# FFN bias moved from TensorE to GpSimd, one buffer for the squares, other first loads, diagonals on VectorE

## The edit

- The FFN bias row, halved, is kept as 128 equal rows in f32 (brow). POOL computes xb = xr + brow for a tile at the start of the period before it is tile a, and the first FFN's residual add on DVE reads xb in place of xr. After the second FFN's last residual add, POOL adds brow to xr (one period later), and the store waits for that. The four bias matmuls of a tile are gone.
- The squares of both 64-token chunks are written to one buffer o2, and ssq_out sums them with 16 matmuls of 128 columns of weights in place of 32 of 64.
- The big weights are laid out by partition on the host, the POOL queue issues all five loads one behind the other, and wg no longer serves as a staging buffer (dg does). x of tile 0 is loaded before the others.
- The 48 diagonals dg are made on DVE, behind the statistics of tile 0, and not on POOL.
- There is one more period, in which POOL adds the bias of the last tile.

```diff
-    m["wqT"] = np.ascontiguousarray(g["L0_attn_Wq"][perm].T)
+    m["wqT"] = by_partition(g["L0_attn_Wq"][perm].T)
...
-        brow32 = sb("brow32", [1, C], F32)
-        brow = sb("brow", [1, C], BF16)
-        ones = sb("ones", [1, 128], BF16)
+        brow = sb("brow", [128, C], F32)
+        xb = sb("xb", [128, C], F32)
...
-        stage = [xr[i][:, :] for i in range(XB)] + [wg[:, i * 2048:(i + 1) * 2048].bitcast(F32) for i in range(2)]
+        stage = [xb[:, :]] + [xr[i][:, :] for i in range(1, XB)] + [dg[:, i * 2048:(i + 1) * 2048].bitcast(F32) for i in range(2)]
...
             def token_major(kind, n, act_T, w, nh):
                 b = open_group(kind, n)
-                if kind[0] == "f":
-                    e.matmul(out=D[b][:, :], lhsT=ones[:, :], rhs=brow[:, nh * 512:(nh + 1) * 512], start=True, stop=False)
...
             def ssq_out(s):
-                for c in range(2):
-                    for b in range(8):
-                        out = SB[c * 64:(c + 1) * 64, 384 + 2 * b:386 + 2 * b]
-                        e.matmul(out=out, lhsT=q2[s % 2][:, b, c * 64:(c + 1) * 64], rhs=sel2[:, :],
-                                 start=True, stop=False)
-                        i = e.matmul(out=out, lhsT=o2[c][:, b * 64:(b + 1) * 64], rhs=sel2[:, :],
-                                     start=False, stop=True)
+                for b in range(8):
+                    out = SB[:, 384 + 2 * b:386 + 2 * b]
+                    e.matmul(out=out, lhsT=q2[s % 2][:, b, :], rhs=sel2[:, :], start=True, stop=False)
+                    i = e.matmul(out=out, lhsT=o2[:, b, :], rhs=sel2[:, :], start=False, stop=True)
...
+            def first_residual(kind, n, nh):      # DVE; reads xb, writes xr
+                b = bank_of(kind, n)
+                half = slice(nh * 512, (nh + 1) * 512)
+                e.wait_ge(s_dfull[b], nth(kind, n) + 1)
+                e.tensor_tensor(out=xr[n % XB][:, half], in0=xb[:, half], in1=D[b][:, :],
+                                op=Alu.add).then_inc(s_dfree[b], 1)
...
+                if p == -1:                       # DVE, behind the statistics of tile 0
+                    for t in range(48):
+                        e.tensor_scalar(out=dg[:, t * 128:(t + 1) * 128], in0=ident[:, :], scalar1=cw[:, t:t + 1],
+                                        scalar2=None, op0=Alu.mult)
+                    e.drain().then_inc(s_dg, 1)
...
-                e.activation(out=o2[c][:, :], in_=O[c][:, :], func=Act.Square).then_inc(s_o2, 1)
+                e.activation(out=o2[:, :, c * 64:(c + 1) * 64], in_=O[c][:, :], func=Act.Square).then_inc(s_o2, 1)
...
+            for name, dst, done in [("wbgT", wbg, ldkv), ("wkvT", wkv, ldkv), ("wqT", wq, ldq), ("wgT", wg, ldg),
+                                    ("wpT", wp, ldp)]:
+                e.dma_start(out=dst[:, :], in_=dr[name][:, :]).then_inc(done, 16)
             e.wait_ge(ldc, 16 * NLDC)
-            for t in range(48):
-                e.tensor_scalar(out=dg[:, t * 128:(t + 1) * 128], in0=ident[:, :], scalar1=cw[:, t:t + 1], scalar2=None,
-                                op0=Alu.mult)
-            e.drain().then_inc(s_dg, 1)
-            e.wait_ge(s_wf, 16)
...
             e.wait_ge(ldm, 16 * 6)
             e.wait_ge(s_init, 1)
+            e.wait_ge(s_wf, 16)
...
+            def add_bias_in(n):
+                e.wait_ge(ldx[n % XB], 16 * (n // XB + 1))
+                e.wait_ge(s_x1, upto(n - 1))
+                e.tensor_tensor(out=xb[:, :], in0=xr[n % XB][:, :], in1=brow[:, :], op=Alu.add).then_inc(s_xb, 1)
...
             for p in PERIODS:                     # POOL
                 a, n1, q, s, w = p, p + 1, p - 1, p - 2, p - 3
+                if live(n1) and n1 > 0:
+                    add_bias_in(n1)
+                if live(w - 1):
+                    e.wait_ge(s_x3, upto(w - 1))
+                    e.tensor_tensor(out=xr[(w - 1) % XB][:, :], in0=xr[(w - 1) % XB][:, :], in1=brow[:, :],
+                                    op=Alu.add).then_inc(s_xo, 1)
                 if live(s):
                     e.wait_ge(s_S32, 2 * s + 1)
...
                 if live(n1):
                     rstd("1", n1)
+                if n1 == 0:
+                    e.wait_ge(ldb, 16)
+                    e.tensor_scalar(out=brow[:, :], in0=brow[:, :], scalar1=0.5, scalar2=None, op0=Alu.mult)
+                    e.drain()
+                    add_bias_in(0)
...
             for n in range(NT):                   # SP
-                e.wait_ge(s_x3, n + 1)
+                e.wait_ge(s_xo, n + 1)
                 e.dma_start(out=out_d[n * TL:(n + 1) * TL, :], in_=xr[n % XB][:, :]).then_inc(stored[n % XB], 16)
```

More of the change, by code:

```diff
@@ L57, in host_constants, with by_partition @@
     return m
+def by_partition(w):
+    return np.ascontiguousarray(w.reshape(8, 128, -1).transpose(1, 0, 2).reshape(128, -1))
 def host_layout(inputs, core):
@@ L64, in host_layout @@
     m["x"] = np.ascontiguousarray(g["L0_attn_x"][core])
-    m["wqT"] = np.ascontiguousarray(g["L0_attn_Wq"][perm].T)
[L66 to L70, removed]
+    m["wqT"] = by_partition(g["L0_attn_Wq"][perm].T)
+    m["wgT"] = by_partition(g["L0_attn_Wgate"][perm].T)
+    m["wpT"] = by_partition(g["L0_attn_Wproj"].T[perm])
+    m["wkvT"] = by_partition(np.concatenate([g["L0_attn_Wk"], g["L0_attn_Wv"]], axis=0).T)
+    m["wbgT"] = by_partition(np.concatenate([g["L0_attn_Wgk"][KV_RP], g["L0_attn_Wbeta"][KV_RP]], axis=0).T)
     row = np.concatenate([g["L0_attn_dt_bias"][KV_RP], g["L0_attn_b_beta"][KV_RP], g["L0_attn_A_log"][KV_RP]])
     m["bgrow"] = np.ascontiguousarray(np.tile(row[None, :], (128, 1)))
-    m["ffn_b"] = np.ascontiguousarray(g["L0_ffn_b"][None, :])
+    m["ffn_b"] = np.ascontiguousarray(np.tile(g["L0_ffn_b"][None, :], (128, 1)))
     m["ffn_WT"] = np.ascontiguousarray(g["L0_ffn_W"].T)
@@ L93, in din @@
         dr[name] = nc.dram_tensor(name, shape, dtype, kind="ExternalInput").ap()
-    for n, s in [("x", [T, C]), ("wqT", [C, C]), ("wgT", [C, C]), ("wpT", [C, C]), ("wkvT", [C, 512]),
-                 ("wbgT", [C, 8]), ("bgrow", [128, 12]), ("ffn_b", [1, C]), ("ffn_WT", [C, C]),
+    for n, s in [("x", [T, C]), ("wqT", [128, 8 * C]), ("wgT", [128, 8 * C]), ("wpT", [128, 8 * C]),
+                 ("wkvT", [128, 8 * 512]), ("wbgT", [128, 64]), ("bgrow", [128, 12]), ("ffn_b", [128, C]), ("ffn_WT", [C, C]),
                  ("lora_downT", [100, 4]), ("down_aux", [100, C]), ("lora_upT", [4, 50]), ("up_auxT", [50, C]),
@@ L196, in build_program @@
         Sdec = sb("Sdec", [128, 2, 64], F32)
-        o2 = [sb(f"o2_{i}", [128, 512], BF16) for i in range(2)]
+        o2 = sb("o2", [128, 8, 128], BF16)
         tg = sb("tg", [128, 8, 128], BF16)
@@ L201, in build_program @@
         og = sb("og", [128, 8, 128], BF16)
-        ldlora, ldkv, ldq, ldg, ldp, ldc, ldm = [
-            sem(n) for n in ("ldlora", "ldkv", "ldq", "ldg", "ldp", "ldc", "ldm")]
+        ldlora, ldkv, ldq, ldg, ldp, ldc, ldm, ldb = [
+            sem(n) for n in ("ldlora", "ldkv", "ldq", "ldg", "ldp", "ldc", "ldm", "ldb")]
         ldwf = [sem(f"ldwf{i}") for i in range(8)]
@@ L207, in build_program @@
         stored = [sem(f"stored{i}") for i in range(XB)]
-        s_init, s_negA, s_lt, s_ltps, s_wf, s_dwps, s_dg, s_bias = [
-            sem(n) for n in ("s_init", "s_negA", "s_lt", "s_ltps", "s_wf", "s_dwps", "s_dg", "s_bias")]
+        s_init, s_negA, s_lt, s_ltps, s_wf, s_dwps, s_dg, s_xb, s_xo = [
+            sem(n) for n in ("s_init", "s_negA", "s_lt", "s_ltps", "s_wf", "s_dwps", "s_dg", "s_xb", "s_xo")]
         s_mv = {k: sem("s_mv" + k) for k in "123"}
@@ L216, in build_program @@
         s_dfree = [sem("s_dfree0"), sem("s_dfree1")]
-        s_x1, s_x2, s_x3 = [sem(n) for n in ("s_x1", "s_x2", "s_x3")]
+        s_x1, s_x3 = [sem(n) for n in ("s_x1", "s_x3")]
         s_bg, s_z, s_zact, s_gk, s_R, s_beta = [sem(n) for n in ("s_bg", "s_z", "s_zact", "s_gk", "s_R", "s_beta")]
@@ L235, in live @@
             return 0 <= n < NT
-        PERIODS = range(-1, NT + 3)
+        PERIODS = range(-1, NT + 4)
         DENSE = [("kv", 0), ("q0", 0), ("wp0", -3), ("ckv", 0), ("wp1", -3), ("q1", 0), ("cq0", 0), ("f10", 1),
@@ L255, in build_program @@
         lt3, lt5 = qt[0][0:4, :, :], qt[1][0:50, :, :]
-        NLDC = 6
+        NLDC = 5
         WFB = [D[0], D[1], O[0], O[1]] * 4
-        stage = [xr[i][:, :] for i in range(XB)] + [wg[:, i * 2048:(i + 1) * 2048].bitcast(F32) for i in range(2)]
+        stage = [xb[:, :]] + [xr[i][:, :] for i in range(1, XB)] + [dg[:, i * 2048:(i + 1) * 2048].bitcast(F32) for i in range(2)]
         def rp(ap):
@@ L300, in token_major @@
                                  rhs=w[:, cb * C + nh * 512: cb * C + (nh + 1) * 512],
-                                 start=(cb == 0 and kind[0] != "f"), stop=(cb == 7))
+                                 start=(cb == 0), stop=(cb == 7))
                 i.then_inc(s_dfull[b], 1)
@@ L605, in dve_program @@
```

(38 more changed lines are left out.)

## The program it belongs to

```python
def ffn(h):                      # h: (8, 8192, 1024)
    delta_W = up_aux @ (lora_up @ (lora_down @ down_aux))
    return h @ W.T + b + h @ delta_W.T
def attn(h):
    q, k, v = (short_conv(h @ Wq.T), short_conv(h @ Wk.T), short_conv(h @ Wv.T))   # 4 taps
    g = silu(h @ Wgate.T)        # beta = sigmoid, gk = -exp(A)*softplus, each per head
    # per token: S = S*exp(gk); S += beta*k*(v - k.S); o = q.S / 8   (q, k l2-normed)
    o = o * rsqrt(mean(o*o) + 1e-5) * rms_w       # over the 64 features of a head
    return (o * g) @ Wproj.T
x = x + 0.5 * ffn(layernorm(x))
x = x + attn(layernorm(x))
x = x + 0.5 * ffn(layernorm(x))
```

## Baseline

| | before |
|---|---|
| time, median of 3 (lowest to highest) | 2396.71 us (2393.84 to 2397.34) |
| the profiled execution, its own time | 2395.75 us |
| its span (slowest of 8 cores) | 2394.2 us |
| spans of the 8 cores | 2381.2 to 2394.2 us |
| PE busy | 2249.7 us, 94% |
| DVE busy | 1357.6 us, 57% |
| ACT busy | 1157.1 us, 48% |
| POOL busy | 1260.6 us, 53% |
| granted TensorE clock, mean | 0.989 to 0.994 of full speed by core |

### One profiled run, no edit

The page is one execution under the profiler, slowest core; times in us unless marked ns, Lnnn a source line. Parts: engine busy times, 40 slices in busy tenths (PEclk is TensorE's granted clock), DMA queues, the critical chain, the costliest instruction groups (busy, mean ns, idle before and its releaser), DMA issues.

```text
span 2394.2 us, 91341 instructions; the slowest of 8 cores (2381.2 to 2394.2 us)
## 1 busy us (share of the span) xinstructions
PE 2249.7 (94%) x34324; PEld 1578.6 (66%) x34324; DVE 1357.6 (57%) x2972; ACT 1157.1 (48%) x2114; POOL 1260.6 (53%) x3004
## 2 busy tenths in 40 slices
PE   1389999999999999999999999999999999999996
PEld 0277677667667776766766776667677667767762
DVE  2045656565665656556565665556556565665653
ACT  0155455454555545455554545555455555555541
POOL 5155555555555555555555555655555565555551
PEclk9999999999999999999999999999999999999998
DMA  8400011001101100110110011011011101101000
GB/s 184 71 2 20 20 38 38 32 25 38 38 20 38 38 29 29 38 38 20 37 38 29 29 38 37 21 38 38 20 38 38 37 20 38 38 20 38 29 20 27
DMA packets 27166, 85.03 MB, mean 36 GB/s; under 512 B 5083, under 2 KB 6107, under 8 KB 26738
## 3 DMA queue, kind: packets, MB, share of 16 engines
q1 hardware_dynamic: 21170, 71.52, 8.4%
q0 software_dynamic: 5568, 7.67, 2.2%
HBM read 53.28 MB, written 33.55 MB: 36 GB/s over the span
## 4 chain that ended last, share of the span: by engine, by line
PE 77%; issue 7%; DVE 6%; ACT 5%; ACTq 2%; POOL 2%; DMA 0%; DVEq 0%; POOLq 0%; SPq 0%
PE D L299 25%; PE D L308 21%; PE D L317 6%; PE TR L324 4%; PE D L297 3%; DVE qt L691 3%; PE PP L373 2%; PE PP L388 2%; ACT hT L797 2%; PE O L425 2%; PE PP L377 2%; DVE gate L645 2%; PE SB L448 1%; ACTq L905 1%; PE SB L417 1%
## 5 line engine op out<-in xcount | busy, mean ns | idle before, releaser
L299 PE MATMUL D<-wf,hT 128*128 128x512 bf16 x2048 | 493.1, 384 | 0.0
L792 ACT ACTIVATE hb<-xr,rs 128x1024 bf16<-128x1024 f32 x192 | 238.3, 1241 | 285.6 <-POOL rs L947 285.3
L640 DVE TENSOR_TENSOR xr<-xr,D 128x512 f32<-128x512 f32 x384 | 260.7, 679 | 179.1 <-PE D L299 178.9
L299 PEld LDWEIGHTS D<-wf,hT 128*128 128x128 bf16 x2048 | 180.8, 98 | 244.5 <-issue 66.1
L308 PE MATMUL D<-hT,wg 128*128 128x128 bf16 x4096 | 249.6, 219 | 22.8 <-DVE gate L645 22.4
L993 POOL TENSOR_TENSOR Sdec<-S,dec 128x128 f32<-128x128 f32 x64 | 25.6, 401 | 459.3 <-DVE S L666 459.3
L308 PEld LDWEIGHTS D<-hT,wg 128*128 128x128 bf16 x4096 | 229.8, 98 | 56.8 <-issue 51.1
L826 ACT ACTIVATE EE<-PP 128x512 bf16<-128x512 f32 x256 | 152.8, 597 | 210.4 <-PE PP L377 190.2
L308 PE MATMUL D<-hT,wq 128*128 128x128 bf16 x4096 | 252.3, 220 | 0.0
L299 PE MATMUL D<-wp,og 128*128 128x512 bf16 x1024 | 244.5, 382 | 0.0
L308 PEld LDWEIGHTS D<-hT,wq 128*128 128x128 bf16 x4096 | 233.5, 98 | 2.6
(11 more groups left out here) (167 smaller groups left out, 4711.5 us busy)
## 6 DMA issues: line engine op xcount, KB each, us to landing
xr<-x SPq DMA_DIRECT2D x64, 512.0 KB, 3.8
out<-xr SPq DMA_DIRECT2D x64, 512.0 KB, 2.7
xr<-ffn_WT SPq DMA_DIRECT2D x6, 512.0 KB, 10.6
wq<-wqT POOLq DMA_DIRECT2D x1, 2048.0 KB, 37.5
wg<-wgT POOLq DMA_DIRECT2D x1, 2048.0 KB, 17.8
wp<-wpT POOLq DMA_DIRECT2D x1, 2048.0 KB, 28.6
wg<-ffn_WT SPq DMA_DIRECT2D x2, 512.0 KB, 14.2
wkv<-wkvT POOLq DMA_DIRECT2D x1, 1024.0 KB, 27.5
```

Of the source, the lines that this page charges most:

```text
L299: i = e.matmul(out=D[b][:, :], lhsT=act_T[:, cb, :], rhs=w[:, cb * C + nh * 512: cb * C + (nh + 1) * 512], start=(cb == 0 and kind[0] != " ...
L640: e.tensor_tensor(out=half, in0=half, in1=D[b][:, :], op=Alu.add).then_inc(s_dfree[b], 1)
L792: e.activation(out=hb[k][:, :], in_=xr[n % XB][:, :], func=Act.Identity, scale=rs[k][:, 1:2], bias=rs[k][:, 2:3]).then_inc(s_hb[k], 1)
```

## A guess before measuring

The prediction took TensorE to bound the steady part: 2397 - 82 - 32 (TensorE's savings) + 13 (waits) + 2.5 (end) - 20 (start) = 2278 us. It forecast 2275 us, range 2232 to 2318.

## Timing with the edit

Faster: a run takes 3.4% less time than it did.

| | before | after |
|---|---|---|
| time, median | 2395.28 us (2392.55 to 2397.34, 4 runs) | 2312.79 us (2311.05 to 2314.18, 4 runs) |
| ratio, 95% interval | | 0.9656 [0.9639, 0.9673] |
| the profiled execution, its own time | 2395.75 us | 2314.18 us |
| its span | 2394.2 us | 2312.3 us |
| PE busy | 2249.7 us | 2081.8 us |

The changed kernel is 3.4% faster; 82 us of span are gone. The matmuls with wbg stand once in each period, so their first and last start part the span into three: 12.4 us were won before tile 0's projections, 68.8 us in the 63 periods (1.09 us each), and 0.7 us behind them.

A forecast was written before the change was run, and what follows sets the result against it.

The forecast's parts named there:

- without a gap: TensorE in the steady part: its instructions follow one another between two groups, so work removed comes off all 64 tiles.
- TensorE's savings: TensorE, per tile: four bias matmuls gone save 82 us, half as many sum-of-squares matmuls 0.50 us a tile, 32 us.
- the number of the prediction: TensorE: each bias matmul holds its next group back by 0.32 us, four a tile.
- The waits that surface: Steady periods: 0.2 us a tile, 13 us, given back because little of POOL's idle stretch is left.
- POOL's two adds: POOL before the first Sdec: about 2.2 us each, 4.4 us a tile; 6.2 of 7.28 us idle used up.
- The way to the other side: POOL's adds slow to 4.3 us beside VectorE's reads, POOL sets the period, 2460 us; chance of slower 0.04.
- The start: Before TensorE's first work, idle 63.87 us behind POOL's rs and weight loads: 20 us off, 5 to 45 possible.
- The diagonals: At the start: they no longer hold back the last two weight loads, part of the 20 us taken off.
- The end: Behind the last tile: the store waits for one more POOL add, 2.5 us longer.

## Looking back

### Why the prediction was right in direction and mechanism, and off in its terms

The kernel became faster by 82 us (ratio 0.9656 [0.9639, 0.9673]); 2275 us was forecast, 2312.79 was measured, 5 us inside the upper end of the range. The main cause is the one that was forecast: TensorE, nearly without a gap between groups before, has less to do. The kernel before without its four bias matmuls, and with nothing in their place, is 49.4 us shorter in its 63 periods (55.5 us of span); putting the old sum of squares back into the changed kernel makes its 63 periods 22.8 us longer; the start gives 12.4 us in the two traces. (The three are measured from different sides and need not add up exactly.)

- **TensorE's savings, forecast at 82 + 32 = 114 us.** Right, and rather low. The periods became 68.8 us shorter while TensorE's two main waits grew by 57.7 us, so 126.5 us of its time went. The sum of squares alone fell from 1.00 to 0.47 us a tile. With all four bias matmuls left out the periods fall by 49.4 us while the two waits grow by 38.2, which is 0.35 us for each of the four; with three of them left out it is 0.32 us for each, the number of the prediction.
- **The waits that surface, forecast at 0.2 us a tile, 13 us.** This is the step that failed. It was sized by what POOL's adds leave of POOL's idle stretch, and the chains beside the saved work were not looked at. TensorE's waits for ScalarE's kvt and for VectorE's gate grew from 24.3 to 82.0 us, 57.7 in all, 0.9 us a tile. Hence nearly half of TensorE's saving did not arrive. One of the two was to be seen before: TensorE already waited 22.4 us for the gate, in most periods, right behind f20 (the first half of the second FFN), so "without a gap" did not hold there.
- **Which waits, and why.** kvt, the transposed k and v on their way out of PSUM, is made by ScalarE behind hb of norm 3 (the normalised tile), which needs POOL's rs of norm 3 (one over the standard deviation), which in POOL's order stands behind some 20 dependent softplus steps. That chain had been just ahead of TensorE; the work that was taken away stands in front of the point where they meet. Moving the three rs instructions ahead of two products and one small multiplication, with no work taken away, brought this wait from 49.6 to 1.9 us and the 63 periods down by 30.9 us. The second chain runs from the transposes of norm 3 over ScalarE's hT, qc and exponentials and VectorE's bb, qt, og and gate, back to the bank D that the second gate projection needs. It takes a nearly fixed time, 7.63 us in the mean before and 7.64 without the bias matmuls. Beside it TensorE has one group of convolutions, small matmuls, only one projection, and f20. The bias matmul of f20 filled that wait: with this one kept and the other three left out the kernel took 2342.1 us, without all four 2340.8 us (0.9788 and 0.9781 of before), and the wait was 24.8 against 51.4 us. In the changed kernel this chain is shorter, 7.33 us, so the gate wait is 32.4 us and not 51.4.
- **POOL's two adds, forecast at 2.2 us each in an idle stretch of 7.28 us, so that POOL "should just keep out of the way".** Right. They take 2.36 us each, and POOL still waits 1.33 us behind them. With both left out the period stays at 33.68 against 33.66 us. The way to the other side, adds that slow down beside VectorE to 4.3 us, did not happen.
- **The start, forecast at 20 us.** Right in kind, with 12.4 us in the two profiled cores; over the eight cores the matmuls with wbg start at 99.9 to 106.5 us before and at 89.7 to 94.1 after. The diagonals do matter, as the prediction had it, but by a drain behind them: POOL finished them at 48.66 and issued the loads of wg and wp only at 58.25, 0.9 us after wq had landed (19.81 + 37.5 = 57.3). Without that drain wp is issued at 21.86 and not at 59.18, 37.3 us earlier, but it takes 53.5 us to land in place of 28.6, behind four other loads. So it lands 12.4 us earlier, at 75.4 and not at 87.8, and POOL, which stood at its next drain until then both times, goes on at 75.86 and not at 87.96.
- **The end, forecast at +2.5 us for one more add.** The tail behind the last start of the matmuls with wbg is 0.7 us shorter than before. With both adds left out it is 93.7 us, with them 97.9, before 98.6: the add costs 4.2 us, and what the last tiles are spared pays for it.

In sum 126.5 - 57.7 + 12.4 + 0.7 = 81.9 us, the difference of the spans (2394.2 - 2312.3). The first term is itself worked out from the periods and the two waits, so this sum is bookkeeping; that PE is busy for 129.6 us less in the trace with all its records bears it out. That the forecast still came within 38 us is in part luck: the waits were 45 us larger than forecast and the start 8 us smaller, while TensorE's saving was 12 us and the end 3 us better, and the prediction gives no working for the width of its range.

### What to carry to other kernels

When work is taken from a saturated engine, list at each place where it joins another engine's chain how far ahead that chain is; the saving counts only up to that slack, and a profile that shows hardly a wait there says nothing about how near one is. Then look for filler: an instruction in front of a wait that is already in the profile is free, and removing it only lengthens the wait, as with the bias matmul of f20 in front of the gate wait. Afterwards the cheapest gain may be order alone, as here, where three instructions put forward gave 31 us more in the 63 periods.

### What the runs showed of the hardware that was not expected

**A drain on POOL covers its own DMAs.** In the kernel before, the changed one and the one with the small loads first, POOL stood at the first drain behind its last load until that load had landed, to within about 0.5 us: 87.8 and 87.96, 75.4 and 75.86, 75.5 and 76.00. POOL's rows of the first two, before and after, with the releaser "issue", which says that the profile shows nothing it waited for, and the landing of wp from the two pages' DMA rows, 28.6 and 53.5 us:

```profile
59.18 0.91 POOL L935 DMA_DIRECT2D wp<-wpT  x1
```

```profile
wp<-wpT POOLq DMA_DIRECT2D x1, 2048.0 KB, 28.6
```

```profile
21.86 0.57 POOL L933 DMA_DIRECT2D wp<-wpT  x1
...
75.86 0.59 POOL L944 TENSOR_TENSOR rs<-rs,cst_s 128x1 f32<-128x1 f32 x1 [3.27 <-issue]
```

```profile
wp<-wpT POOLq DMA_DIRECT2D x1, 2048.0 KB, 53.5
```

The counterpart is the changed kernel with rs of norm 3 earlier. There wp landed at 68.7 us (19.63 + 49.1), before POOL's first step behind the loads, and the drain behind that step held POOL for 0.91 us only:

```profile
19.63 0.56 POOL L933 DMA_DIRECT2D wp<-wpT  x1
...
70.31 0.24 POOL L942 TENSOR_SCALAR rs<-mv 128x1 f32<-128x1 f32 x1 [50.11 <-DMA sel_s<-sel]
71.45 0.59 POOL L944 TENSOR_TENSOR rs<-rs,cst_s 128x1 f32<-128x1 f32 x1 [0.91 <-issue]
```

Here it was the last small load that held the first step. Whether the drain waits for the data or for something that ends with it wasn't tried.

**A tiny VectorE instruction is held for as long as a POOL instruction runs.** bb, 128x4, takes 0.16 us, or up to 0.7 us when POOL's product Dm is under way. In the kernel before without bias matmuls, VectorE's row and POOL's rows of the same moment:

```profile
1206.80 0.68 DVE L685 TENSOR_TENSOR bb<-beta,rk 128x4 f32<-128x4 f32 x1
```

```profile
1206.79 0.67 POOL L1015 TENSOR_TENSOR Dm<-Dx,maskI_s 128x256 bf16<-128x256 bf16 x1
```

bb starts 0.01 us after POOL's product and ends 0.02 us after it. The Trainium skill, "SBUF — State Buffer", section "SBUF: two separate sides", says that a VectorE instruction with two SBUF inputs and a GpSimd instruction that reads SBUF exclude each other for the whole instruction, whichever starts first; this trace agrees. In the kernel before, between 400 and 2000 us, 36 of 45 bb took over 0.25 us, and each of the 36 ended 0.01 to 0.03 us after a Dm that was under way. Once it met a step of rs on one column instead (885.20, 0.27 us) and was not held: bb at 885.24 took 0.16 us. The mean of bb over all tiles is 445 ns before and 202 ns after, and bb stands in the chain to the gate. The rows, before and after (busy us, mean ns):

```profile
L687 DVE TENSOR_TENSOR bb<-beta,rk 128x4 f32<-128x4 f32 x64 | 28.5, 445 | 5.1 <-issue 0.4
```

```profile
L691 DVE TENSOR_TENSOR bb<-beta,rk 128x4 f32<-128x4 f32 x64 | 12.9, 202 | 5.4 <-issue 0.8
```

The likely reason is that the kvt wait shifted TensorE's part against POOL's, so that the two meet less often; that was not isolated. The means go with the waits in part: 455 ns without the bias matmuls and 310 with the old sum of squares, where the kvt wait is small, but also 194 with rs of norm 3 earlier, where there is none and POOL's order is another. POOL's long adds slow none of VectorE's residual adds: the mean of VectorE's residual adds is 680 and 674 ns after, 679 before.
